# Normalised rows staged with even features ahead of odd ones, normalised on VectorE, in another queue order

### What does this kernel compute?

```python
xn = layernorm(x)                        # no gamma, no beta
out = gelu(xn)
u = out / norm(out)                      # row by row
seq_sim = max over s < t of (u[t] . u[s])
gate = 1 - alpha + alpha * exp(-tau * (w * seq_sim + (1 - w) * (u @ ema_norm)))
xm = k0 * xn[t-1] + k1 * xn[t] + k2 * xn[t+1]
scores = tanh(xm @ Wo1 + bo1) @ Wo2 + bo2        # 9 experts
e = argmax(scores)
y = (xm @ W1[e] + b1[e]) @ W2[e] + b2[e]
result = x + out * gate + layernorm(xn + y) * gamma + beta
```

### What does the change do?

The staging rows get the shape (4, 2, 128): first the even features, then the odd ones. The normalisation reads `x_sb` in steps of two floats and writes each half without gaps; the transposes read 128 floats side by side; the gelu reads the staged row in order and writes `out_sb` in steps of two floats, so that `out_sb` keeps its old layout. All tiles are normalised on VectorE, and one semaphore replaces two. In the last group the staging rows hold `x + beta`, seen flat as before. The queue places of nearly all steps change; a few are shown.

```diff
@@ -36,119 +36,119 @@
 TURNS = dict(
...
-    rows_keep=(20,),
-    tap_max=(22,),
-    tap_turn=(7,),
-    tap_top=(26,),
+    rows_keep=(17,),
+    tap_max=(19,),
+    tap_turn=(6,),
+    tap_top=(22,),
...
-    tap_scale=(28,),
-    w1_max=(29,),
+    tap_scale=(24,),
+    w1_max=(35,),
...
-    w1_high_a=(36,),
-    w1_high_b=(37,),
+    w1_high_a=(29,),
+    w1_high_b=(34,),
...
-    norm=(12, 13, 16, 17, 18, 21, 23, 24, 43, 44, 48, 49, 52, 58, 61, 62, 88, 90, 92, 95, 107, 125, 129, 132, 143,
-        151, 164, 169, 185, 194, 196, 201),
+    norm=(11, 13, 16, 18, 21, 23, 36, 41, 76, 77, 78, 79, 81, 82, 83, 84, 129, 131, 132, 137, 143, 167, 168, 173,
+        189, 190, 195, 210, 237, 242, 243, 247),
-    transpose=(1, 3, 4, 5, 6, 9, 12, 13, 31, 32, 34, 35, 36, 37, 39, 40, 55, 67, 68, 72, 77, 78, 86, 90, 97, 102,
-        103, 105, 108, 110, 111, 114),
+    transpose=(1, 3, 4, 5, 7, 9, 13, 18, 31, 32, 33, 34, 36, 37, 38, 39, 58, 62, 63, 64, 66, 83, 86, 87, 99, 102,
+        105, 110, 125, 134, 135, 136),
-    gelu=(1, 3, 6, 7, 10, 11, 12, 14, 45, 50, 51, 55, 60, 67, 69, 71, 97, 98, 99, 100, 109, 133, 134, 141, 146,
-        153, 166, 173, 187, 198, 199, 203),
+    gelu=(1, 2, 6, 7, 12, 20, 24, 30, 45, 47, 48, 50, 53, 56, 57, 59, 89, 90, 91, 97, 118, 134, 135, 140, 148, 151,
+        159, 171, 192, 197, 198, 204),
...
 )
@@ -283,6 +283,12 @@
         def by_expert(w, k):
             return w[:, k, 0:EM - M].rearrange("p (e m) -> p e m", m=M)
 
+        def in_row(parts):
+            return parts.rearrange("t k p -> t (k p)")
+
+        def parted(row):
+            return row.rearrange("t (p k) -> t k p", k=KD)
+
         def feature(row, k):
             return row.rearrange("t (p k) -> t k p", k=KD)[:, k]
 
@@ -310,7 +316,7 @@
         ss = sb("ss", [P, NT])
         ss_b = sb("ss_b", [P, NT])
         rnorm = sb("rnorm", [P, 2, NT])
-        xn_st = sb("xn_st", [P, 4, D])
+        xn_st = sb("xn_st", [P, 4, KD, P])
         junk = sb("junk", [P, 2, D])
         unit_st = sb("unit_st", [P, 4, D])
         xnT = sb("xnT", [P, KD, T + 2])
@@ -422,7 +428,6 @@
         w2_parts = sem("w2_parts")
         gelu_done = sem("gelu_done")
         ss_ready = sem("ss_ready")
-        xn0_ready = sem("xn0_ready")
         xn_ready = sem("xn_ready")
         tx_done = sem("tx_done")
         m2_done = sem("m2_done")
@@ -729,7 +734,7 @@
                     pool.wait_ge(affine_loaded, 16 * len(affine_loads))
                     pool.wait_ge(tx_done, NT * B)
                     pool.wait_ge(gelu_done, NT * B)
-                    nc.gpsimd.tensor_tensor(xn_st[:, i], x_sb[:, b, t], bet[:, :], ALU.add).then_inc(beta_in, 1)
+                    nc.gpsimd.tensor_tensor(in_row(xn_st[:, i]), x_sb[:, b, t], bet[:, :], ALU.add).then_inc(beta_in, 1)
                 else:
                     pool.wait_ge(w_gamma, Y + 1)
                     nc.gpsimd.tensor_tensor(z[:, g, i], z[:, g, i], bet[:, :], ALU.add).then_inc(w_affine, 1)
@@ -790,23 +795,10 @@
                 nc.scalar.copy(w2h[:, :, :], w2s[:, :, :])
                 nc.scalar.copy(b2h[:, :], b2s[:, :]).then_inc(w2_split, 1)
 
-            def norm(n, t):
-                if n == 0:
-                    return
-                X = NT * n + t
-                act.wait_ge(nb_ready, span_no(n, span_of(t)))
-                need(act, tx_done, X - 3)
-                need(act, gelu_done, X - 3)
-                nc.scalar.activation(xn_st[:, t % 4], x_sb[:, n, t], ACT.Identity, bias=nbias[:, n, t:t + 1],
-                                     scale=rstd[:, n, t:t + 1]).then_inc(xn_ready, 1)
-
             def gelu(n, t):
                 X = NT * n + t
-                if n == 0:
-                    act.wait_ge(xn0_ready, t + 1)
-                else:
-                    act.wait_ge(xn_ready, NT * (n - 1) + t + 1)
-                nc.scalar.activation(out_sb[:, n, t], xn_st[:, t % 4], ACT.Gelu_apprx_tanh).then_inc(gelu_done, 1)
+                act.wait_ge(xn_ready, X + 1)
+                nc.scalar.activation(parted(out_sb[:, n, t]), xn_st[:, t % 4], ACT.Gelu_apprx_tanh).then_inc(gelu_done, 1)
 
             def square(n, t):
                 S = NT * n + t
@@ -909,7 +901,7 @@
                                      scale=zr[:, g, i:i + 1]).then_inc(w_norm, 1)
 
             run({"w1_high_a": w1_high_a, "w1_high_b": w1_high_b, "w2_high": w2_high, "gelu": gelu, "square": square, "keep_x": keep_x,
-                 "norm": norm, "tap0": tap0, "mix_hi": mix_hi, "unit": unit, "unit_hi": unit_hi, "tanh": tanh,
+                 "tap0": tap0, "mix_hi": mix_hi, "unit": unit, "unit_hi": unit_hi, "tanh": tanh,
                  "keep_h8": keep_h8, "keep_pick": keep_pick, "high": high, "affine": affine,
                  "z_square": z_square, "w2_mean": w2_mean})
 
@@ -1081,14 +1073,12 @@
                         ALU.mult).then_inc(nb_ready, 1)
 
             def norm(n, t):
-                if n:
-                    return
                 X = NT * n + t
                 dve.wait_ge(nb_ready, span_no(n, span_of(t)))
                 need(dve, tx_done, X - 3)
                 need(dve, gelu_done, X - 3)
-                ts(xn_st[:, t % 4], x_sb[:, n, t], rstd[:, n, t:t + 1], nbias[:, n, t:t + 1],
-                   ALU.mult, ALU.add).then_inc(xn0_ready, 1)
+                ts(xn_st[:, t % 4], parted(x_sb[:, n, t]), rstd[:, n, t:t + 1], nbias[:, n, t:t + 1],
+                   ALU.mult, ALU.add).then_inc(xn_ready, 1)
 
             def bound_ss(n, h):
                 rows = summed_together(n, h)
@@ -1250,7 +1240,7 @@
                 rest = x_sb[:, b, t]
                 if G == LAST_G:
                     dve.wait_ge(beta_in, i + 1)
-                    rest = xn_st[:, i]
+                    rest = in_row(xn_st[:, i])
                 stt(out_sb[:, b, t], out_sb[:, b, t], gate[:, b, t:t + 1], rest, ALU.mult, ALU.add).then_inc(gated, 1)
 
             def final(G, i):
@@ -1343,14 +1333,11 @@
                 X = NT * n + t
                 if X == 0:
                     pe.wait_ge(consts, 1)
-                if n == 0:
-                    pe.wait_ge(xn0_ready, t + 1)
-                else:
-                    pe.wait_ge(xn_ready, NT * (n - 1) + t + 1)
+                pe.wait_ge(xn_ready, X + 1)
                 short_free("transpose", n, t)
                 rows = rows_in(short("transpose", n, t))
                 for k in range(KD):
-                    last = nc.tensor.transpose(rows[:, k], feature(xn_st[:, t % 4], k), ident[:, :])
+                    last = nc.tensor.transpose(rows[:, k], xn_st[:, t % 4, k], ident[:, :])
                 last.then_inc(tx_done, 1)
 
             def unit_turn(n, t):
```

More of the change, by code:

```diff
@@ L57 @@
+    w1_max=(35,),
+    w1_turn=(12,),
+    w1_top=(37,),
+    w1_spread=(15,),
+    w1_scale=(40,),
+    more_scale=(48,),
+    w1_high_a=(29,),
+    w1_high_b=(34,),
+    w1_low_a=(52,),
+    w1_low_b=(57,),
+    w2_mean=(18,),
+    w2_max=(25,),
     w2_turn=(10,),
[L58 to L61, removed]
+    w2_top=(34,),
+    w2_spread=(11,),
+    w2_scale=(54,),
+    w2_high=(40,),
     w2_low=(16,),
-    ema_norm=(49,),
-    ema_pow=(13,),
-    constants=(87,),
@@ L75 @@
-    gelu=(1, 3, 6, 7, 10, 11, 12, 14, 45, 50, 51, 55, 60, 67, 69, 71, 97, 98, 99, 100, 109, 133, 134, 141, 146,
-        153, 166, 173, 187, 198, 199, 203),
[L77 to L151, removed]
+    ema_norm=(26,),
@@ new lines @@
+    ema_pow=(4,),
+    constants=(101,),
+    row_stats=(1, 2, 4, 5, 6, 8, 10, 12, 31, 33, 38, 39, 42, 44, 45, 51, 64, 66, 72, 73, 86, 87, 88, 89, 98, 100,
+        104, 105, 106, 107, 110, 130),
+    variance=(3, 9, 15, 0, 0, 62, 0, 0, 113, 0, 0, 165),
+    invert=(1, 2, 3, 0, 0, 14, 0, 0, 26, 0, 0, 44),
+    shift=(7, 14, 20, 0, 0, 74, 0, 0, 126, 0, 0, 187),
+    norm=(11, 13, 16, 18, 21, 23, 36, 41, 76, 77, 78, 79, 81, 82, 83, 84, 129, 131, 132, 137, 143, 167, 168, 173,
+        189, 190, 195, 210, 237, 242, 243, 247),
@@ new lines @@
+    transpose=(1, 3, 4, 5, 7, 9, 13, 18, 31, 32, 33, 34, 36, 37, 38, 39, 58, 62, 63, 64, 66, 83, 86, 87, 99, 102,
+        105, 110, 125, 134, 135, 136),
+    gelu=(1, 2, 6, 7, 12, 20, 24, 30, 45, 47, 48, 50, 53, 56, 57, 59, 89, 90, 91, 97, 118, 134, 135, 140, 148, 151,
+        159, 171, 192, 197, 198, 204),
+    square=(4, 9, 11, 14, 15, 22, 25, 33, 46, 49, 70, 72, 73, 74, 76, 78, 94, 95, 96, 105, 127, 136, 137, 142, 150,
+        157, 166, 173, 193, 199, 201, 205),
+    keep_x=(3, 5, 8, 10, 13, 19, 26, 32, 51, 52, 54, 55, 58, 60, 64, 65, 93, 102, 104, 108, 109, 141, 143, 144,
+        170, 174, 179, 190, 207, 217, 218, 219),
@@ new lines @@
+    bound_ss=(30, 49, 0, 135, 0, 182, 0, 269),
+    invert_ss=(5, 12, 0, 29, 0, 47, 0, 74),
+    tap0=(16, 17, 35, 36, 61, 62, 68, 80, 111, 114, 145, 146, 208, 209, 220, 221),
+    tap1=(27, 28, 53, 56, 94, 109, 114, 115, 191, 193, 227, 228, 253, 271, 279, 281),
+    tap2=(29, 32, 55, 60, 108, 124, 125, 136, 196, 199, 232, 236, 263, 275, 284, 287),
```

(66 more changed lines are left out.)

### What did one profiled run look like?

One profiled execution on the slowest core, in us unless ns is written; L12 is line 12 of the kernel. 1 busy time (PEld: TensorE's weight loads), 2 busy tenths in 40 slices (PEclk: granted clock), 3 DMA queues, 4 the chain that ended last, 5 costly groups with the idle time before them and its releaser, 6 DMA issues.

```text
span 237.7 us, 4470 instructions
## 1 busy us (share of the span) xinstructions
PE 199.8 (84%) x1375; PEld 129.4 (54%) x1375; DVE 198.1 (83%) x491; ACT 164.6 (69%) x430; POOL 165.5 (70%) x186
## 2 busy tenths in 40 slices
PE   0545596769999999997999999999999999995840
PEld 0414333533668656666554767765584776473630
DVE  3989978987997978887879997888999696688576
ACT  2599476998998899998999456677633575153430
POOL 5372966904784164975699746959795787977894
PEclk9999999959999999999799999999999999999795
DMA  6898000220005000007032010435011411420013
GB/s 184 229 308 281 0 0 3 67 50 0 1 4 119 0 0 0 3 16 191 3 92 68 3 44 3 92 95 139 0 47 50 110 44 47 115 79 16 0 44 132
DMA packets 17906, 15.92 MB, mean 67 GB/s; under 512 B 1984, under 2 KB 17883, under 8 KB 17883
## 3 DMA queue, kind: packets, MB, share of 16 engines
q1 hardware_dynamic: 16548, 14.97, 22.2%
q10 hardware_dynamic: 1334, 0.66, 1.1%
HBM read 11.17 MB, written 4.46 MB: 66 GB/s over the span
## 4 chain that ended last, share of the span: by engine, by line
PE 66%; ACT 10%; DVE 8%; DMA 6%; issue 5%; SPq 4%; DVEq 0%; ACTq 0%
PE hP L1411 22%; PE simP L1390 15%; PE shortP L1455 5%; PE shortP L1456 5%; PE shortP L1454 5%; PE shortP L1430 3%; DMA x_sb<-in_L_attn_x 3%; PE shortP L1364 2%; DMA mask<-onehots 2%; ACT junk L817 2%; PE shortP L1451 2%; PE shortP L1353 1%; PE shortP L1452 1%; SPq L568 1%; DVE stats L1061 1%
## 5 line engine op out<-in xcount | busy, mean ns | idle before, releaser
L1390 PE MATMUL simP<-uT 128*128 128x512 f16 (+3 forms) x288 | 55.3, 328 | 6.1 <-DVE uT L1102 4.1
L708 POOL TENSOR_TENSOR hl<-hm,hh 128x512 f16<-128x512 f32 x32 | 40.0, 1256 | 25.5 <-ACT hh L890 25.4
L1411 PE MATMUL hP<-xmT,w1h 128*128 128x512 f16 x160 | 45.2, 409 | 0.8 <-DVE hm L1202 0.7
L1390 PEld LDWEIGHTS simP<-uT 128*128 128x128 f16 x288 | 25.5, 99 | 25.2 <-DVE uT L1102 5.2
L1456 PE MATMUL shortP<-w2l,hh 128*128 128x256 f16 x128 | 35.6, 278 | 0.0
L1455 PE MATMUL shortP<-w2h,hl 128*128 128x256 f16 x128 | 35.6, 278 | 0.0
L1454 PE MATMUL shortP<-w2h,hh 128*128 128x256 f16 x128 | 35.5, 277 | 0.0
L1132 DVE TENSOR_REDUCE smax<-simP 128x1 f32<-128x512 f32 (+3 forms) x48 | 26.3, 549 | 6.1 <-PE simP L1390 5.8
L900 ACT ACTIVATE wide<-z,zmean 128x256 f32<-128x256 f32 x32 | 16.1, 504 | 21.2 <-DVE z L1218 21.1
L890 ACT CAST hh<-hm 128x512 f16<-128x512 f32 x32 | 19.6, 616 | 12.1 <-DVE hm L1202 12.0
L697 POOL TENSOR_TENSOR xmT<-mixt,xmT 128x512 f16<-128x512 f32 x16 | 20.4, 1280 | 10.9 <-ACT xmT L860 10.8
(11 more groups left out here) (182 smaller groups left out, 478.3 us busy)
## 6 DMA issues: line engine op xcount, KB each, us to landing
mask_sb<-onehots SPq DMA_DIRECT2D x16, 256.0 KB, 4.0
out<-out_sb SPq DMA_DIRECT2D x14, 256.0 KB, 2.2
x_sb<-in_L_attn_x SPq DMA_DIRECT2D x3, 1024.0 KB, 9.2
x_sb<-in_L_attn_x SPq DMA_DIRECT2D x4, 256.0 KB, 3.6
w1s<-in_L_ffn_W ACTq DMA_DIRECT2D x1, 576.0 KB, 7.5
w2s<-in_L_ffn_W SPq DMA_DIRECT2D x1, 512.0 KB
mask<-onehots SPq DMA_DIRECT2D x8, 64.0 KB, 3.8
tB<-onehots SPq DMA_DIRECT2D x16, 32.0 KB, 3.0
```

What stands on the lines that cost most here:

```text
L708: nc.gpsimd.tensor_tensor(hl[:, g, q - 1], hm[:, m % 4], hh[:, g, q - 1], ALU.subtract).then_inc(lo_done, 1)
L1390: last = mm(bank[:, 0:w], u[:, i * KD + k, t * P:(t + 1) * P], u[:, j * KD + k, lo * P:hi * P], start=(n == 0), stop=(n == len(terms) - 1))
L1411: last = mm(hP[H % 2][:, :], (w1h, w1l)[i][:, k, cols], xmT[:, b % 2, j * KD + k, g * GW:(g + 1) * GW], start=(n == 0), stop=(n == len(ter ...
```

### What were the times without the change?

| | us |
|---|---|
| median of 3 runs (lowest, highest) | 241.07 (239.46, 242.68) |
| the profiled execution | 239.48 |
| its span in the profile | 237.7 |
| TensorE matmuls busy | 199.8 (84%) |
| VectorE busy | 198.1 (83%) |
| ScalarE busy | 164.6 (69%) |
| GpSimd busy | 165.5 (70%) |
| chain that ended last | TensorE 66%, ScalarE 10%, VectorE 8%, DMA 6%, issue 5% |

### What was predicted before the run?

ScalarE and TensorE together were taken to bound 40 to 120 us, TensorE alone 120 to 200 us. Shorter transposes, mostly, and fewer waits for ScalarE gave 241.1 - 2.6 = 238.5 us, range 231.5 to 246 us.

### Faster or slower?

Run time went up by 2.8%.

The kernel with the change took 246.55 us (245.16 to 247.33, 4 runs) against 240.26 us (238.83 to 242.68, 4 runs) for the kernel before on the same chip: a ratio of 1.028 (95% interval 1.023 to 1.034). It is slower by 6.3 us. The profiled execution took 247.33 us, with a span of 245.6 us.

A forecast was written before the change was run, and what follows sets the result against it.

The forecast's parts named there:

- The shorter transposes gain 2.3 us, most of what is gained.: Transposes of the staged rows on TensorE: 64 fall from 309 to 273 ns, 2.3 us, about 1.7 in batches 1 to 3.
- 24 normalisations put 9.8 us on VectorE.: Normalisations of batches 1 to 3, between 39.7 and 111.8 us: 24 x 0.408 = 9.8 us added to VectorE.
- Reading in steps of two: VectorE's normalisation reading the rows with a stride: assumed to cost VectorE nothing, though no row showed it.
- VectorE's later work moves behind 120 us, where it has 9.0 us free, and 2.6 us are gained in all.: Stretch from 40 to 120 us: VectorE allows 0.6 us unless later work moves out; some 2.6 us gained expected.
- 14.3 us less on ScalarE: Normalisations leaving ScalarE: 24 x 0.596 = 14.3 us off it, leaving 61.5 us needed between 40 and 120 us.
- The start and the end should stay within a microsecond.: The start, with batch 0 already on VectorE, and the end after the last expert group: each within a microsecond.
- The strongest way to the other side: VectorE full from 40 to 120 us, TensorE waiting: half of 9.8 us plus 2 us, about 247 us; slower chance 0.24.
- 79.4 of 80 us for VectorE: Stretch from 40 to 120 us: the time VectorE would need there with the moved normalisations, against TensorE's 72.0 us.

### Why the kernel became slower, and what the prediction missed

**The cause.** The change is slower by 6.3 us (246.55 against 240.26), and each of its two large parts is by itself enough for that. With the new layout and the new queue order, but ScalarE normalising as before (each normalisation put where VectorE's had stood in time), the kernel took 246.1 us against 239.2. With VectorE normalising and all other steps at their old places it took 248.2 us. The layout alone cost nothing (239.06 against 239.21). In the changed kernel it is the new queue order that keeps the time up: giving the normalisations back to ScalarE gained nothing clear of noise. From 40 to 120 us the new order does well: TensorE gets 73.6 us of work done there as before (67.3 in the old order with VectorE normalising). It pays behind 120 us. TensorE is idle for 4.0 us between 120 us and its last hidden product (the last 128x512 product of the last expert group), against 0.2 us before, and nearly all of it, 3.7 us, is spent waiting for VectorE's masks, maxima and similarity operands. Then it waits 7.9 us instead of 3.6 for the operands of the last expert group. With ScalarE normalising in the new order the two are 2.7 and 7.9 us, so they belong to the order and not mainly to VectorE's added work.

**"The shorter transposes gain 2.3 us, most of what is gained."** They became shorter as forecast, 309 to 273 ns, and are worth nothing that can be measured: with the layout alone the kernel took 239.06 us against 239.21. The step that failed is counting an engine's own saved time as time of the kernel in a stretch where it also waits for others. In the kernel before, the matmuls of these transposes waited 4.5 us for ScalarE's copies of earlier ones, and with the new layout ScalarE's strided normalisation and gelu each grew by some 20 ns, 1.1 us in all. Which of the two takes the gain wasn't separated.

**"24 normalisations put 9.8 us on VectorE."** Mis-sized: they took 17.0 us, with a median of 548 ns. Reading in steps of two, which was put at nothing, did cost VectorE nothing: where no GpSimd operation ran beside them they took 0.39 to 0.41 us. But 14 of the 24 ended just after a GpSimd operation had ended, and 12 of these took over 0.5 us. One of them, kernel after, VectorE and then GpSimd:

```profile
125.06 1.25 DVE L1080 TENSOR_SCALAR xn_st<-x_sb,rstd,nbias 128x256 f32<-128x256 f32 x1
```

```profile
124.46 1.70 POOL L713 TENSOR_TENSOR hl<-hm,hh 128x512 f16<-128x512 f32 x1
```

GpSimd's subtraction ends at 124.46 + 1.70 = 126.16 us, the normalisation at 126.31, 0.15 us later, and all 14 show this distance. The rows of batch 0 from which the 408 ns were taken stem from 8 to 12 us, when GpSimd ran only products on 128x3. The Trainium skill, "SBUF — State Buffer", section "SBUF: two separate sides", says that GpSimd and a VectorE operation that takes two ports, or has two inputs in SBUF, share one pair of ports as an exclusive lock, which the first to start keeps for its whole instruction while the other is blocked. The 14 agree with that rule, but not all of the others do, and what was measured decides. One normalisation started at 74.31 us, inside a GpSimd product on 128x8 that ran from 73.81 us for 2.08 us, and took 0.40 us. Two that overlapped with GpSimd's scaling of 128x256 rows took 0.56 us and ended 0.3 us ahead of it.

That the holds make the moved work dearer, 17.0 us for 9.8, is read from the rows; what they cost the kernel isn't settled. With 24 idle row statistics of 412 ns, never held, put on VectorE in the old order the kernel took 245.6 us, with 24 idle normalisations in the same places 246.5 us, and with neither 239.1 to 239.9 us. So most of the cost by the medians, 5.7 of 6.6 us, is there without a hold. The share of the holds may still be up to some 2.5 us, as the runs with statistics had the lower granted clock, and TensorE was idle for 9.5 us between 40 and 120 us with the statistics and for 13.6 with the normalisations.

**"VectorE's later work moves behind 120 us, where it has 9.0 us free, and 2.6 us are gained in all."** This step failed, and it carried the sign. Work did move there: 4 of the 24 normalisations start behind 120 us. But behind 120 us TensorE had no wait before (it was busy for 79.8 of 80 us), and now it waits 3.7 us for VectorE. The exchange, 14.3 us less on ScalarE for 17.0 us on VectorE, gained nothing: in the new order the kernel takes 246.1 us with ScalarE normalising and 246.6 us with VectorE normalising. And VectorE has no free time to give just because it is idle for 10 of 80 us. In the old order, idle statistics of 9.9 us cost 5.7 us, more than half. TensorE's matmuls then waited 5.3 us between 40 and 120 us for VectorE's maxima and masks, which stand behind the added work in VectorE's queue, against 2.1 us for VectorE with the layout alone. Free time on an engine with one fixed queue was read as if it could be placed at will.

**"The start and the end should stay within a microsecond."** The start did: up to 40 us TensorE was busy for 21.2 us, against 21.4 before. The end grew by 2.5 us (20.8 to 23.3 us behind the last hidden product). This could have been read from the queue table: the last cast moved from the place ahead of the four affine steps of the group before to behind them (328 against 329 to 332 in the old table, 308 against 304 to 307 in the new one), and the last subtraction on GpSimd likewise from ahead of the gamma products to behind them. Making just these places late in the old order cost 3.9 us (243.72 against 239.85). Putting them back in the changed kernel shortened TensorE's wait from 7.9 to 4.9 us, but the kernel took 245.66 us, not clearly less. Up to 0.7 us of the 2.5 can be the clock: with the layout alone, in the old order, the wait was 3.6 us as before and the stretch took 21.5 us, at a mean granted clock of 0.72 against 0.78.

**The strongest way to the other side** was named as VectorE being full between 40 and 120 us, with TensorE waiting behind it and a time of about 247 us. The time came out close, the way only in part. It describes the old order with VectorE normalising (TensorE busy for 67.3 us between 40 and 120 us, 248.2 us in all), not the changed kernel, whose TensorE lost nothing in that stretch; that the time fits it as well is luck. The sum had slips of its own: 241.1 + 4.9 + 2.0 is 248.0 and not 247, strided access added nothing on VectorE, and either number lies outside the range, which ended at 246. The rows gave 79.4 of 80 us for VectorE, and that was a warning, not a fit.

**Open.** Which queue places make the 5.4 us ahead of the end of the last hidden product wasn't found. Exchanging the queue of one engine alone between the two orders wasn't tried. Nor is it shown how the new order would do with its places fitted to ScalarE's normalisations; part of the 246.1 us may come from that.

### What carries over to other kernels?

When work is moved onto an engine whose fixed queue also frees the bottleneck's banks, price it as time on the path, not against the engine's idle time: here 9.9 us of idle work cost 5.7 us. When a table of queue places comes with a change, look in it for steps that the bottleneck needs standing behind steps that nobody needs yet, at the end above all: four such places alone cost 3.9 us here. Try the parts of a joint change singly, but don't expect the costs to add: here +8.9 us (VectorE normalises), +6.9 us (new order) and 0 (layout) made +6.3 us.

### What did the runs show of the hardware?

A VectorE tensor_scalar on 128x256 f32 that took 0.40 us alone took 1.95 us beside a GpSimd tensor_tensor on 128x1024, and ended 0.15 us after it; beside subtractions on 128x512 it took up to 1.29 us, with the same distance. Beside a GpSimd tensor_tensor on 128x8 it took 0.40 us, as alone. A row statistic over the same data stayed between 402 and 427 ns. Reading its source in steps of two floats cost the tensor_scalar nothing (392 to 413 ns where it wasn't held). Reading the transposes' source in such steps made the weight load 209 ns instead of 142 and the matmul 309 instead of 273, and ScalarE's gelu was 16 to 25 ns longer when it wrote in such steps. TensorE's granted clock was at the lower of its two levels, 1.2 GHz (a granted share of 0.50 from 226 to 236 us), when it started again after the wait of 7.9 us. The length of the wait doesn't decide that alone: after waits of 3.6 us it started at 2.4 GHz in the kernel before and at 1.2 GHz with the layout alone. A 128x256 expert matmul took 0.42 us at the lower level and 0.27 us at 2.4 GHz, as these rows show, kernel after and then kernel before:

```profile
230.33 0.42 PE L1439 MATMUL shortP<-tailB,tB 128*128 128x256 f16 x1
```

```profile
220.59 0.27 PE L1452 MATMUL shortP<-tailB,tB 128*128 128x256 f16 x1
```
